# A four-stage transformer kernel on eight cores: an earlier weight stream, moved negations, and the last five outputs of the cross attention scaled by ScalarE

## The chip, the cores and the metric

The program runs on the 8 cores of one Trainium2 chip. Each core computes 2 of the 16 batch entries and exchanges nothing with the others. The metric is the device time in microseconds (us) of the slowest core. Three runs of the kernel before took 416.2, 416.3 and 416.85 us (median 416.3).

## What is computed

`x` is (16, 128, 256), `ctx` is (16, 128, 256). Four residual layers follow each other:

```python
x = x + L0_xattn(layernorm(x), ctx, ctx, gamma)   # 8 heads over the 128 channels, softmax over 256
x = x + L0_ffn(layernorm(x), ...)                 # 16 experts, top 4, clipped SwiGLU, hidden 256
x = x + L1_xattn(layernorm(x), ctx, ...)          # 16 heads of 128, 8 groups; keys of x and of ctx; rounded to fp8
x = x + L1_ffn(layernorm(x), ...)                 # causal attention (16 heads, 4 kv heads) + MoE, 8 experts, top 2
```

In `L1_xattn` each attention output is divided by `proj_smooth * in_scale` channel by channel, clamped, rounded to bf16 and then to fp8, and multiplied with `wproj`.

## The kernel before

One block per stage, written per engine, with semaphores between the engines; each engine runs its instructions strictly in the order written. In this text "VectorE" is DVE, "ScalarE" is ACT, "TensorE" is PE and "GpSimd" is POOL of the rows. The stages, with their part of the profiled span:

- **a**, `layer0_attention` (0 to 53 us): 16 steps (2 batches x 8 heads). TensorE makes scores, transposes probabilities and multiplies with values; VectorE the query, the minimum, the reciprocal; ScalarE the exponential; GpSimd scales the probabilities (L305).
- **b**, `moe` with 16 experts (53 to 130 us), one weight chunk per step. Each step is 24 matmuls of `project` (L623) and 12 of `down` (L660), two steps later. Between the last steps `ContextHeads.fill` (L848) makes the keys and values of `ctx` in eight fills, f = 0 to 7; ScalarE copies them out (`evacuate`, L857).
- **c**, `CrossTokens` and `attention` with `CrossForm` (130 to 266 us): a norm, eight scaled copies of the tokens (L1046), their rounding on VectorE, upper and lower bf16 parts (L1055, L1073), then 16 steps u (8 groups x 2 batches).
- **d**, `attention` with `CausalForm` (266 to 342 us): 8 steps.
- **e**, the second `moe` (342 to 415 us): 16 steps.

**Weights.** `Weights` streams 60 chunks through 16 slots. A chunk n is loaded by GpSimd's queue as an upper bf16 part (`load`, L191); another engine writes its negative into the lower part (`negate_on_vector`, L196, in stage a; `negate`, L205, on ScalarE afterwards); then GpSimd issues a DMA that adds the float32 chunk to it (`lower`, L214), so upper plus lower is the weight. `fetch(n)` is `lower(n)` and `load(n + 4)`. `lower(n)` waits until chunk n is negated; `negate(n)` waits until its upper part has landed; a load waits until the chunk 16 places before is used up. Chunks 0 to 15 belong to b, 16 to 19 to the `ctx` keys, 20 to 35 to c, 36 to 43 to d, 44 to 59 to e. In what follows U(n) and L(n) are the landing of the upper and of the lower part.

**Order of the work.** `ticks(steps, stages, tail, early)` writes software-pipelined code: at tick t it calls each stage function with step t minus its lag, in the order of the list; a hand-written `tail` replaces the last ticks. `BEFORE` (8) is how many fetches stage a does, and sets which chunk ScalarE negates at which step: in stage b it negates chunk 9 + u in step u. `LOADS`, `LOWERS`, `NEGATES` are the tables for c, d and e. In the block of `after_moe` ScalarE alternates evacuations of the fills with four negations:

```python
for f in range(5):
    self.evacuate(act, f)
    if f < self.CHUNKS:
        w.negate(act, FIRST + f + w.BEFORE + 1)
```

The block behind it on ScalarE makes the eight token copies (L1046), which VectorE waits for. In the steps of c, `smoothed` (L1524) on VectorE multiplies the output O(u) out of PSUM into the one buffer `y`; five rounding steps (L975 to L979) turn it into `cat`, which `out_proj` (L1352) uses. `weighted(u + 1)` (L1337) may overwrite O only when `smoothed(u)` has read it. In d, `scores` adds the causal mask by a matmul of `identb` and `mask` (L1318) after each of the four score matmuls (L1315), and GpSimd adds the two rotary halves (`rotate`, L1236) after the planned weight DMAs of the step.

Of the kernel before, what the change touches and what calls it, by code (L numbers as in the profile page):

```python
# [17 lines left out]
P = 128  # L18
# [22 lines left out]
class Kernel:  # L41
# [22 lines left out]
    def load_small(self):  # L64
# [14 lines left out]
        def _(sp):  # L79
# [54 lines left out]
class Weights:  # L134
# [10 lines left out]
    BEFORE = 8  # L145

    LOADS = {
        "c": {**{u: [32 + u] for u in range(4)}, **{u: [27 + u] for u in range(9, 16)}},
# [4 lines left out]
        "c": {**{u: [28 + u] for u in range(8)}, 13: [36], 14: [37], 15: [38]},  # L153
# [4 lines left out]
        "c": {**{u: [29 + u] for u in range(7)}, 11: [36], 12: [37], 13: [38], 14: [39], 15: [40]},  # L158
# [80 lines left out]
def layer0_attention(k: Kernel, w: Weights, scope):  # L239
# [31 lines left out]
    def _(pool):  # L271
# [16 lines left out]
        pool.wait_ge(k.ctx_hi, 1)  # L288
        pool.tensor_tensor(k.ctx2[:, 1], k.ctxT[:], k.ctx2[:, 0], ALU.subtract).then_inc(k.ctx_lo, 1)
# [3 lines left out]
        w.load(pool, 0)  # L293

# [24 lines left out]
    def _(dve):
# [47 lines left out]
        def negate(u):  # L367
            if u % 2 == 0:
                w.negate_on_vector(dve, u // 2)
        ticks(STEPS, [(-1, measure), (-1, query), (0, minimum), (1, reciprocal), (1, cross_scales), (3, negate),  # L370
                      (5, update)])
        w.negate_on_vector(dve, w.BEFORE)

    @block.scalar
    def _(act):
        act.wait_ge(k.ctxT_in, 16)
        act.activation(k.ctx2[:, 0], k.ctxT[:], ACT.Copy).then_inc(k.ctx_hi, 1)
# [17 lines left out]
        ticks(STEPS, [(1, exps), (3, evacuate)])  # L395
# [69 lines left out]
def moe(k: Kernel, w: Weights, m: Moe, buf: MoeBuffers, scope, src, src_ok, out=None, beside=None):  # L465
# [357 lines left out]
class ContextHeads:  # L823
# [836 lines left out]
```

## Time and profile before

| | value |
|---|---|
| runs | 416.2, 416.3, 416.85 us |
| the profiled execution's own time | 416.76 us |
| its span on the slowest core (core 0) | 414.9 us; the other cores 411.7 to 414.3 us |
| busy share of the span | TensorE 87%, weight loads 67%, VectorE 68%, ScalarE 60%, GpSimd 41% |
| chain that ended last, by engine | TensorE 30%, VectorE 21%, "issue" 20%, GpSimd 12%, DMA 10%, ScalarE 6% |
| mean granted TensorE clock | 0.963 on core 0; dies 0.958 and 0.960 |

All times in the prediction are of core 0 of this one execution, counted from the start of its span; 1.9 us lie outside the span, and the execution is 0.5 us above the median.

### The profile page before, as it was taken

How to read it: one execution, taken by the hardware profiler on the slowest of the kernel's cores; microseconds unless marked ns; L12 is line 12 of the kernel's file. 1: busy time of each engine (PE TensorE's matmuls, PEld its weight loads, DVE VectorE, ACT ScalarE, POOL GpSimd, SP SyncE). 2: the span in 40 equal slices, each digit the busy share in tenths (PEclk: the TensorE clock that was granted, in tenths of full speed). 3: DMA queues.
4: the chain of work that ended last, by engine and by line, in shares of the span. 5: the costliest groups of instructions: out<-in, count | busy, mean ns of one | idle time of the engine just before them, and what ended most of it. 6: DMA issues, size and time to landing. Idle time of an engine off the chain costs nothing.

```text
span 414.9 us, 7925 instructions; the slowest of 8 cores (411.7 to 414.9 us)
## 1 busy us (share of the span) xinstructions
PE 359.2 (87%) x2711; PEld 280.1 (67%) x2720; DVE 283.4 (68%) x863; ACT 249.3 (60%) x585; POOL 170.4 (41%) x232
## 2 busy tenths in 40 slices
PE   7699989999999346989999988757899878999996
PEld 3365458888774025888888876425667656888885
DVE  4399588988894086699999999653546636444444
ACT  3555537555555567998779985045777744854321
POOL 4977824223243405565445653344474411420000
PEclk9999999999999958899999999896999998999999
DMA  4999999999999985675343472819999907699000
GB/s 85 121 154 155 162 156 160 158 153 156 156 159 162 158 128 68 76 94 57 32 65 62 65 99 47 126 9 149 156 153 154 146 12 115 93 156 133 2 2 26
DMA packets 20952, 44.81 MB, mean 108 GB/s; under 512 B 4384, under 2 KB 5424, under 8 KB 20912
## 3 DMA queue, kind: packets, MB, share of 16 engines
q0 software_dynamic: 17280, 43.00, 72.2%
q1 hardware_dynamic: 3632, 1.31, 1.6%
q8 instruction: 22, 0.36, 0.3%
q14 instruction: 18, 0.15, 0.1%
HBM read 87.03 MB, written 0.26 MB: 210 GB/s over the span
## 4 chain that ended last, share of the span: by engine, by line
PE 30%; DVE 21%; issue 20%; POOL 12%; DMA 10%; ACT 6%; DVEq 0%; POOLq 0%; ACTq 0%
PE ps L623 12%; PE ps L660 4%; DVE ca_nq L1485 4%; POOL ca_rstd L1228 4%; DMA w_lower<-in_b_w 4%; DMA w_upper<-in_c_w 4%; DVE ca_stats L1459 3%; POOL w_lower L214 3%; PE ps L1352 2%; DMA w_upper<-in_b_w 2%; PE ps L1315 2%; POOL w_upper L191 2%; DVE ca_y L1524 2%; PE ps L1294 2%; PE ps L433 1%
## 5 line engine op out<-in xcount | busy, mean ns | idle before, releaser
L205 ACT ACTIVATE w_lower<-w_upper 128x1536 bf16<-128x1536 bf16 (+2 forms) x51 | 68.8, 1355 | 32.8 <-DMA w_upper<-in_c_w 17.4
L623 PE MATMUL ps<-m_XT,w_upper 128*128 128x256 bf16 x512 | 87.0, 275 | 0.5 <-DVE m_XT L714 0.5
L623 PE MATMUL ps<-m_XT,w_lower 128*128 128x256 bf16 x256 | 70.5, 275 | 0.0
L623 PEld LDWEIGHTS ps<-m_XT,w_upper 128*128 128x128 bf16 x512 | 50.4, 99 | 7.5 <-DVE m_XT L714 1.1
L660 PE MATMUL ps<-w_upper,m_hT 128*128 128x256 bf16 x256 | 43.6, 272 | 2.4 <-DVE x L809 2.1
L1294 PE MATMUL ps<-w_upper,ct_xs 128*128 128x256 bf16 (+1 forms) x256 | 37.1, 261 | 2.3 <-DVE ct_xs L1073 2.3
L660 PE MATMUL ps<-w_lower,m_hT 128*128 128x256 bf16 x128 | 34.9, 272 | 0.0
L788 DVE TENSOR_TENSOR m_hT<-m_hid,m_hT 128x512 bf16<-128x512 f32 x32 | 22.1, 690 | 18.0 <-ACT m_hT L584 17.9
L214 POOL DMA_DIRECT2D w_lower<-in_e_w x16 | 15.2, 949 | 45.0 <-ACT w_lower L205 45.0
L1228 POOL TENSOR_TENSOR ca_rstd<-ca_var,half 128x6 f32<-128x6 f32 x16 | 21.7, 1355 | 22.5 <-DVE ca_var L1477 22.5
L1416 ACT ACTIVATE ca_qk<-ps,cs_hw 128x256 f32<-128x256 f32 (+1 forms) x64 | 27.9, 539 | 4.7 <-PE ps L1307 4.7
L1208 POOL TENSOR_TENSOR ca_prob<-ca_prob,ca_rsum 128x512 f32<-128x512 f32 x16 | 16.8, 1050 | 33.4 <-DVE ca_rsum L1517 33.4
L1294 PE MATMUL ps<-w_lower,ct_xs 128*128 128x256 bf16 (+1 forms) x128 | 30.4, 260 | 0.0
L660 PEld LDWEIGHTS ps<-w_upper,m_hT 128*128 128x128 bf16 x256 | 24.3, 98 | 7.9 <-issue 2.6
L1294 PEld LDWEIGHTS ps<-w_upper,ct_xs 128*128 128x128 bf16 x256 | 24.3, 104 | 6.3 <-DVE ct_xs L1073 1.9
L623 PEld LDWEIGHTS ps<-m_XT,w_lower 128*128 128x128 bf16 x256 | 25.3, 99 | 3.1
L1405 ACT ACTIVATE ca_prob<-ps,ca_nmax 128x128 f32<-128x128 f32 x64 | 22.9, 380 | 7.1 <-DVE ca_nmax L1510 6.7
L783 DVE TENSOR_TENSOR m_hid<-ps,m_sig 128x512 f32<-128x512 f32 x16 | 11.1, 691 | 22.8 <-ACT m_sig L576 22.7
L214 POOL DMA_DIRECT2D w_lower<-in_b_w x16 | 14.6, 914 | 28.2 <-ACT w_lower L205 24.2
L584 ACT ACTIVATE m_hT<-m_hid 128x512 bf16<-128x512 f32 x32 | 19.8, 620 | 8.3 <-DVE m_hid L783 7.0
L576 ACT ACTIVATE m_sig<-ps 128x512 f32<-128x512 f32 x16 | 9.6, 598 | 24.0 <-PE ps L623 23.8
L214 POOL DMA_DIRECT2D w_lower<-in_c_w x16 | 14.3, 896 | 18.3 <-ACT w_lower L205 18.3
(234 smaller groups left out, 963.5 us busy)
## 6 DMA issues: line engine op xcount, KB each, us to landing
w_upper<-in_b_w POOLq DMA_DIRECT2D x16, 384.0 KB, 13.6
w_lower<-in_b_w POOLq DMA_DIRECT2D x16, 384.0 KB, 14.0
w_upper<-in_e_w POOLq DMA_DIRECT2D x16, 384.0 KB, 10.3
w_lower<-in_e_w POOLq DMA_DIRECT2D x16, 384.0 KB, 9.5
w_upper<-in_c_w POOLq DMA_DIRECT2D x16, 320.0 KB, 13.6
w_lower<-in_c_w POOLq DMA_DIRECT2D x16, 320.0 KB, 11.8
w_upper<-in_d_w POOLq DMA_DIRECT2D x4, 384.0 KB, 6.2
w_lower<-in_d_w POOLq DMA_DIRECT2D x4, 384.0 KB, 7.1
```

What stands on the lines that cost most here:

```text
L205: act.activation(self.parts[1][:, s, cols], self.parts[0][:, s, cols], ACT.Copy, scale=-1.0).then_inc(self.negated, 1)
L214: pool.dma_start(self.parts[1][:, s, cols], self.chunks[n], accum_op=ALU.add).then_inc(self.lower_in[r], 16)
L584: act.activation(hT[:, s, 0].rearrange("p f t -> p (f t)"), hid[:, s, :], ACT.Copy).then_inc(h_hi, 1)
L623: mm = pe.matmul(GU[:, 2 * (u % 2) + half, blocks(f)], w.part(a, FIRST + u, at, at + P), XT[:, b, ch, :], start=(ch == 0 and (a, b) == PRO ...
L660: mm = pe.matmul(OUT[:, e % 2 * B + t, 0:D], hT[:, u % 2, b, f, t * P:(t + 1) * P], w.part(a, FIRST + u, at, at + D), start=(part == 0 and ...
L788: dve.tensor_tensor(hT[:, s, 1].rearrange("p f t -> p (f t)"), hid[:, s, :], hT[:, s, 0].rearrange("p f t -> p (f t)"), ALU.subtract).then ...
L1208: eng.tensor_tensor(prob[:, p], prob[:, p], rsum[:, p, :, None].to_broadcast([P, 4, P]), ALU.mult).then_inc(p_ok, 1)
L1228: pool.tensor_tensor(rstd[:, p, :], var[:, p, :], k.half[:, 0:NH], ALU.pow).then_inc(rstd_ok, 1)
L1294: mm = pe.matmul(QKV[:, bank, lo * P:hi * P], tokens(which, xpart, ch, b), weights, start=(ch == 0 and (wpart, xpart) == PRODUCTS[0]), sto ...
L1405: ins = act.activation(prob[:, p, h, :], S[:, h * P:(h + 1) * P], ACT.Exp, bias=nmax[:, p, h:h + 1], scale=-1.0, accum_out=sums[:, p, h:h ...
L1416: ins = act.activation(qk[:, p, a:b, :].rearrange("p h d -> p (h d)"), TQ[:, a // 4, a % 4 * P:(a % 4 + b - a) * P], ACT.Identity, bias=hw ...
L1485: ins = dve.tensor_scalar(nq[:, p, h, :], source(u, h), mv[:, p, h, 0:1], rstd[:, p, h:h + 1], ALU.subtract, ALU.mult)
```

## The change

It makes these edits at once:

1. `ctxT` is loaded by ScalarE's DMA queue instead of last but the small ones on the SyncE queue; its split into two bf16 parts moves from the start of stage a to its step 8.
2. Weight loads 0 and 1 are issued before the first value copies, 2 and 3 in ticks 0 and 1. `BEFORE` is 7: fetches and VectorE's negations in stage a come two ticks later, there are six fetches in it and one at the start of b, and VectorE does 8 negations instead of 9, the last before the last update of x. ScalarE negates chunk 8 + u in step u of b.
3. The four negations in `after_moe` move into `CrossTokens`: two behind the first four copies of L1055, two behind the last four.
4. From step 11 on (`DRAIN`) ScalarE makes the scaled output, four instructions of 128 columns with a scale pointer each, into two buffers that are the reinterpreted `qs`. VectorE's `smoothed` returns at once there.
5. In d one mask matmul of 512 columns opens the group of scores; GpSimd rotates before it does the weight DMAs.

```diff
-            sp.dma_start(self.ctxT[:], io["ctxT"]).then_inc(self.ctxT_in, 16)
...
+        @self.block.scalar
+        def _(act):
+            act.dma_start(self.ctxT[:], io["ctxT"]).then_inc(self.ctxT_in, 16)
...
-    BEFORE = 8
+    BEFORE = 7
...
-        pool.wait_ge(k.ctx_hi, 1)
-        pool.tensor_tensor(k.ctx2[:, 1], k.ctxT[:], k.ctx2[:, 0], ALU.subtract).then_inc(k.ctx_lo, 1)
...
         w.load(pool, 0)
+        w.load(pool, 1)
+        pool.wait_ge(k.ctxT_in, 16)
...
+            if u < 2:
+                w.load(pool, 2 + u)
+
         def fetch(u):
-            if u % 2 == 0:
-                w.fetch(pool, u // 2)
...
+            n = u // 2 - 1
+            if u % 2 == 0 and 0 <= n < w.BEFORE - 1:
+                w.fetch(pool, n)
...
         def negate(u):
-            if u % 2 == 0:
-                w.negate_on_vector(dve, u // 2)
+            n = u // 2 - 1
+            if u % 2 == 0 and 0 <= n < w.BEFORE:
+                w.negate_on_vector(dve, n)
+            elif u == STEPS - 1:
+                w.negate_on_vector(dve, w.BEFORE)
...
-        w.negate_on_vector(dve, w.BEFORE)
...
-                if f < self.CHUNKS:
-                    w.negate(act, FIRST + f + w.BEFORE + 1)
...
             for v in range(KINDS):
+                if v == N:
+                    heads.negate(act, 0)
+                    heads.negate(act, 1)
                 act.wait_ge(rounded, v // N + 1)
...
+            heads.negate(act, 2)
+            heads.negate(act, 3)
...
+        DRAIN = STEPS - 5
+        spare = [qs[:, p, 0:2, :].rearrange("p h d -> p (h d)").bitcast(BF16).rearrange("p (h q) -> p h q", h=4)
+                 for p in range(2)]
+        y_of = lambda u: spare[u % 2] if u >= DRAIN else y[:]
...
+        def smoothed_late(u):
+
+            if u < DRAIN:
+                return
+            c = group(u)
+            act.wait_ge(nq_dve, STEPS)
+            act.wait_ge(o_ok, u + 1)
+            act.wait_ge(cat_ok, u - 1)
+            for h in range(4):
+                ins = act.activation(y_of(u)[:, h, :], O[:, h * P:(h + 1) * P], ACT.Copy,
+                                     scale=k.cross.smooth[:, c * 4 + h:c * 4 + h + 1])
+            ins.then_inc(o_read, 1)
...
-            tail = [(exps, 1), (evac_qk, 0), (evac_prob, 2), (evac_prob, 1), (exps, 0), (evac_prob, 0)]
...
+            tail = [(exps, 1), (evac_qk, 0), (smoothed_late, 4), (evac_prob, 2), (smoothed_late, 3), (exps, 0),
+                    (evac_prob, 1), (smoothed_late, 2), (evac_prob, 0), (smoothed_late, 1), (smoothed_late, 0)]
...
         def smoothed(u):
+            if u >= DRAIN:
+                return
...
-            ticks(STEPS, [(0, fetch), (0, rotate(0)), (0, rotate(1))])
+            ticks(STEPS, [(0, rotate(0)), (0, rotate(1)), (0, fetch)])
...
+            if not cross:
+                pe.matmul(S, identb[:], mask[:].rearrange("p h k -> p (h k)"), start=True, stop=False,
+                          skip_group_check=True)
             for h in range(4):
                 mm = pe.matmul(S[:, h * P:(h + 1) * P], qk[:, u % 2, h, :], qk[:, u % 2, KHEAD[h], :],
-                               start=True, stop=cross)
-                if not cross:
-                    mm = pe.matmul(S[:, h * P:(h + 1) * P], identb[:], mask[:], start=False, stop=True)
+                               start=cross, stop=True, skip_group_check=not cross)
```

How the order moves at three places. First ScalarE between the last step of stage b and the first of c (`x_kv` the evacuated fills, `w_lower` a negation, `m_gate` the token copies, `ct_xs` the upper parts, `ca_qs` the first step of c). Before:

```order
L857 ACTIVATE x_kv<-ps 128x512
L205 ACTIVATE w_lower<-w_upper 128x1280
L857 ACTIVATE x_kv<-ps 128x512
L1039 UNCONDITIONAL_BRANCH
L1046 ACTIVATE m_gate<-ps,cs_norm 128x256 x8
L857 ACTIVATE x_kv<-ps 128x512 x3
L1055 ACTIVATE ct_xs<-ct_xq,cs_scale 128x256 x8
L1373 UNCONDITIONAL_BRANCH
L1389 ACTIVATE ca_qs<-ps 128x512
```

Now:

```order
L872 ACTIVATE x_kv<-ps 128x512 x5
L1055 UNCONDITIONAL_BRANCH
L1062 ACTIVATE m_gate<-ps,cs_norm 128x256 x8
L872 ACTIVATE x_kv<-ps 128x512 x3
L1074 ACTIVATE ct_xs<-ct_xq,cs_scale 128x256 x4
L208 ACTIVATE w_lower<-w_upper 128x1280 x2
L1074 ACTIVATE ct_xs<-ct_xq,cs_scale 128x256 x4
L208 ACTIVATE w_lower<-w_upper 128x1280 x2
L1399 UNCONDITIONAL_BRANCH
L1415 ACTIVATE ca_qs<-ps 128x512
```

The negations stood ahead of the token copies; now none does, and two of them stand right ahead of the first step's copy.

Second ScalarE at the end of c (`ca_prob` the exponentials, `ca_qk` the last keys and queries, `ca_probT` the transposed probabilities). Before:

```order
L1405 ACTIVATE ca_prob,ca_sums<-ps,ca_nmax 128x128 x4
L1416 ACTIVATE ca_qk<-ps,cs_hw 128x256 x2
L1416 ACTIVATE ca_qk<-ps,cs_hw 128x128 x2
L1429 ACTIVATE ca_probT<-ps 128x512 x2
L1405 ACTIVATE ca_prob,ca_sums<-ps,ca_nmax 128x128 x4
L1429 ACTIVATE ca_probT<-ps 128x512
```

Now:

```order
L1442 ACTIVATE ca_qk<-ps,cs_hw 128x256 x2
L1442 ACTIVATE ca_qk<-ps,cs_hw 128x128 x2
L1469 ACTIVATE ca_qs<-ps,cs_smooth_inv 128x128 x4
L1455 ACTIVATE ca_probT<-ps 128x512
L1469 ACTIVATE ca_qs<-ps,cs_smooth_inv 128x128 x4
L1431 ACTIVATE ca_prob,ca_sums<-ps,ca_nmax 128x128 x4
L1455 ACTIVATE ca_probT<-ps 128x512
L1469 ACTIVATE ca_qs<-ps,cs_smooth_inv 128x128 x4
L1455 ACTIVATE ca_probT<-ps 128x512
L1469 ACTIVATE ca_qs<-ps,cs_smooth_inv 128x128 x8
```

The scaled outputs 11 to 15 stand between the work that was there; the first is behind the last `ca_qk`.

Third GpSimd at the start of d (`da_nq` the rotary sum, `w_lower` and `w_upper` weight DMAs). Before:

```order
L1220 AFFINE_SELECT da_mask<-da_mask 128x128
L214 DMA w_lower<-in_d_wo 128x1024
L214 DMA w_lower<-in_d_w 128x1536
L191 DMA w_upper<-in_e_w 128x1536 x2
L1236 TENSOR_TENSOR da_nq<-da_ra,da_rb 128x512
L1236 TENSOR_TENSOR da_nq<-da_ra,da_rb 128x128
```

Now:

```order
L1245 AFFINE_SELECT da_mask<-da_mask 128x512
L1261 TENSOR_TENSOR da_nq<-da_ra,da_rb 128x512
L1261 TENSOR_TENSOR da_nq<-da_ra,da_rb 128x128
L217 DMA w_lower<-in_d_wo 128x1024
L217 DMA w_lower<-in_d_w 128x1536
L194 DMA w_upper<-in_e_w 128x1536 x2
```

The sum of a step no longer stands behind the step's four DMAs.

## Rows read from the trace of the kernel before

**Rows 1.** Timeline, 0 to 20 us: start us, length us, engine, line, operands [idle before <-releaser]
```profile
7.64 0.63 ACT L377 ACTIVATE ctx<-ctxT 128x512 bf16<-128x512 f32 x1 [5.62 <-DMA ctxT<-in_ctxT]
...
9.45 0.80 POOL L191 DMA_DIRECT2D w_upper<-in_b_w  x1
...
12.27 1.03 POOL L305 TENSOR_TENSOR a_prob<-a_prob,a_rsum 128x512 f32<-128x512 f32 x1
...
16.66 0.63 DVE L196 TENSOR_SCALAR w_lower<-w_upper 128x1536 bf16<-128x1536 bf16 x1 [4.99 <-DMA w_upper<-in_b_w]
...
17.68 1.13 PE L411 MATMUL ps<-ctxn,a_qm 128*128 128x256 f32 x4 [0.86 <-DVE a_qm L339]
```

**Rows 2.** Timeline, end of stage a and first matmul of b
```profile
42.94 1.13 PE L411 MATMUL ps<-ctxn,a_qm 128*128 128x256 f32 x4
...
58.13 0.39 PE L623 MATMUL ps<-m_XT,w_upper 128*128 128x256 bf16 x2 [0.28 <-DVE m_XT L714]
```

**Rows 3.** DMA issues: KB each, median us from issue to landing
```profile
ctxT<-in_ctxT SPq DMA_DIRECT2D x1, 256.0 KB, 4.1
```

**Rows 4.** The page's DMA issues, same columns
```profile
w_upper<-in_b_w POOLq DMA_DIRECT2D x16, 384.0 KB, 13.6
```

**Rows 5.** Chain that ended last, one step of a MoE stage: start us, us
```profile
385.23 2.62 PE ps L623 x24
387.85 1.31 PE ps L660 x12
```

**Rows 6.** Waits, 58 to 160 us: us in total, times, longest us
```profile
ACT w_lower L205 <- DMA w_upper<-in_c_w: 17.4, 9, 3.3
```

**Rows 7.** Timeline, 129 to 156 us, TensorE and ScalarE
```profile
129.45 0.59 PE L848 MATMUL ps<-w_upper,ctx 128*128 128x512 bf16 x2
...
133.12 0.77 PE L961 MATMUL ps<-ident,m_norm 128*128 128x128 f32 x4 [0.91 <-DVE m_norm L910]
...
141.41 1.27 ACT L205 ACTIVATE w_lower<-w_upper 128x1280 bf16<-128x1280 bf16 x1 [2.19 <-DMA w_upper<-in_c_w]
...
143.07 3.75 ACT L1046 ACTIVATE m_gate<-ps,cs_norm 128x256 bf16<-128x256 f32 x8
...
152.14 1.70 ACT L1055 ACTIVATE ct_xs<-ct_xq,cs_scale 128x256 bf16<-128x256 bf16 x4 [2.28 <-DVE ct_xq L979]
...
155.68 0.38 ACT L1396 ACTIVATE ca_kv<-ps 128x256 f32<-128x256 f32 x1 [1.35 <-PE ps L1294]
```

**Rows 8.** Timeline, tail of c and start of d, by engine
```profile
249.44 0.68 DVE L1524 TENSOR_TENSOR ca_y<-ps,cs_smooth_inv 128x512 bf16<-128x512 f32 x1
...
262.40 0.29 DVE L975 TENSOR_SCALAR ca_y<-ca_y 128x512 bf16<-128x512 bf16 x1
...
263.85 0.42 DVE L979 TENSOR_TENSOR ca_cat<-ca_y,ca_big 128x512 bf16<-128x512 f16 x1
...
250.94 1.73 ACT L1416 ACTIVATE ca_qk<-ps,cs_hw 128x256 f32<-128x256 f32 x4
...
270.39 1.51 ACT L1106 ACTIVATE dt_finT<-ps,s_d_chan 128x128 f32<-128x128 f32 x4 [10.48 <-PE ps L961]
```

**Rows 9.** Timeline of d: first rotary sum, first scores, one step
```profile
275.16 0.35 DVE L1501 TENSOR_TENSOR da_rb<-ps,s_d_sin 128x64 f32<-128x64 f32 x2
...
278.88 2.02 POOL L1236 TENSOR_TENSOR da_nq<-da_ra,da_rb 128x512 f32<-128x512 f32 x2
...
281.04 0.74 PE L1307 MATMUL ps<-ident,da_nq 128*128 128x128 f32 x5 [3.74 <-POOL da_nq L1236]
...
313.20 0.39 PE L1315 MATMUL ps<-da_qk 128*128 128x128 f32 x2
...
314.48 1.08 PE L1337 MATMUL ps<-da_probT,da_v 128*128 128x512 f32 x2
```

**Rows 10.** Windows: busy us per engine, then granted TensorE clock, DMA share, GB/s
```profile
120.00:129.00 9.00, 8.28 (x57) 5.30 (x56) 6.73 (x15) 5.04 (x7) 2.84 (x4) 1.00 1.07 158
...
282.00:285.00 3.00, 2.37 (x11) 2.18 (x12) 0.00 (x0) 2.90 (x4) 1.17 (x3) 0.50 1.05 159
```

More of the change, by code:

```diff
@@ L144 @@
     LEAD = 4
-    BEFORE = 8
+    BEFORE = 7
     LOADS = {
-        "c": {**{u: [32 + u] for u in range(4)}, **{u: [27 + u] for u in range(9, 16)}},
+        "c": {**{u: [31 + u] for u in range(5)}, **{u: [27 + u] for u in range(9, 16)}},
         "d": {-1: [43, 44], 0: [45, 46], 1: [47], 2: [48, 49], 3: [50], 4: [51], 5: [52], 6: [53], 7: [54]},
@@ L152 @@
     LOWERS = {
-        "c": {**{u: [28 + u] for u in range(8)}, 13: [36], 14: [37], 15: [38]},
+        "c": {**{u: [27 + u] for u in range(9)}, 13: [36], 14: [37], 15: [38]},
         "d": {-1: [39, 40], 0: [41, 42], 1: [43], 2: [44, 45], 3: [46], 4: [47], 5: [48], 6: [49], 7: [50]},
@@ L157 @@
     NEGATES = {
-        "c": {**{u: [29 + u] for u in range(7)}, 11: [36], 12: [37], 13: [38], 14: [39], 15: [40]},
+        "c": {**{u: [28 + u] for u in range(8)}, 11: [36], 12: [37], 13: [38], 14: [39], 15: [40]},
         "d": {0: [41, 42], 1: [43, 44], 2: [45], 3: [46, 47], 4: [48], 5: [49], 6: [50], 7: [51]},
@@ L306, in scale, with load, ctx_lower @@
                                ALU.mult).then_inc(prob_ok, 1)
+        def load(u):
+            if u < 2:
+                w.load(pool, 2 + u)
         def fetch(u):
-            if u % 2 == 0:
-                w.fetch(pool, u // 2)
-        def load(u):
-            if 1 <= u < w.LEAD:
-                w.load(pool, u)
+            n = u // 2 - 1
+            if u % 2 == 0 and 0 <= n < w.BEFORE - 1:
+                w.fetch(pool, n)
+        def ctx_lower(u):
+            if u == STEPS // 2:
+                pool.wait_ge(k.ctx_hi, 1)
+                pool.tensor_tensor(k.ctx2[:, 1], k.ctxT[:], k.ctx2[:, 0], ALU.subtract).then_inc(k.ctx_lo, 1)
         later = lambda u: root(u) if u else None
-        ticks(STEPS, [(0, value), (0, later), (2, scale), (0, load), (4, fetch)])
+        ticks(STEPS, [(0, value), (0, later), (2, scale), (0, load), (4, fetch), (2, ctx_lower)])
     @block.vector
@@ L367, in negate, with ctx_upper @@
         def negate(u):
-            if u % 2 == 0:
-                w.negate_on_vector(dve, u // 2)
+            n = u // 2 - 1
[3 more added lines that the diff above has]
+                w.negate_on_vector(dve, w.BEFORE)
         ticks(STEPS, [(-1, measure), (-1, query), (0, minimum), (1, reciprocal), (1, cross_scales), (3, negate),
                       (5, update)])
-        w.negate_on_vector(dve, w.BEFORE)
     @block.scalar
     def _(act):
-        act.wait_ge(k.ctxT_in, 16)
-        act.activation(k.ctx2[:, 0], k.ctxT[:], ACT.Copy).then_inc(k.ctx_hi, 1)
+        def ctx_upper(u):
+            if u == STEPS // 2:
+                act.wait_ge(k.ctxT_in, 16)
+                act.activation(k.ctx2[:, 0], k.ctxT[:], ACT.Copy).then_inc(k.ctx_hi, 1)
         def exps(u):
@@ L394, in evacuate @@
                            ACT.Copy).then_inc(evac_ok, 1)
-        ticks(STEPS, [(1, exps), (3, evacuate)])
+        ticks(STEPS, [(1, exps), (3, evacuate), (1, ctx_upper)])
     @block.tensor
@@ L528, in _ @@
             w.planned(pool, tag, -1)
+        else:
+            w.fetch(pool, w.BEFORE - 1)
         for g in range(B):
@@ L1189, in attention @@
         identb = sb("identb", [P, P], BF16)
-        mask = sb("mask", [P, P], BF16)
+        mask = sb("mask", [P, 4, P], BF16)
         rot_q, rot_k, cat_hi = k.sems(f"{tag}a", "rot_q rot_k cat_hi")
@@ L1533, in f @@
                     dve.wait_ge(*summed(u - 2))
-                ins = ROUND_FP8[step](dve, y[:], big[:], cat[:, u % 2, 0])
+                ins = ROUND_FP8[step](dve, y_of(u), big[:], cat[:, u % 2, 0])
                 ins.then_inc(*((cat_ok, 1) if step == 4 else (rounding, 1)))
```

7 lines of the change are left out of this document (5 added, 2 removed).

## The prediction, made before the changed kernel had run

> **What bounds the kernel now.** I read the timeline of the start first. TensorE needs the query of step 5 at 14 us, but VectorE, which makes it, stands at its first negation for 4.99 us until chunk U(0) lands; U(0) was issued at 9.45, because GpSimd's queue began only after `ctxT` had landed and been split [rows 1]. Behind it TensorE is the bound of stage a: from the scores at 17.68 to those ten steps on at 42.94 are 2.53 us a step [rows 1, 2].
>
> Then the chain that ended last, for a MoE step: 2.62 + 1.31 = 3.93 us of matmuls without a gap [rows 5]. Stage b should therefore take 16 x 3.93 = 62.9 us from 58.13, and with three fills at 1.3 (two rows of 0.59 and their weight loads) and 1.4 for biases it should end at 126.5 us, an estimate from these rows; it ends at 129.45 [rows 2, 5, 7]. The waits name the reason: ScalarE stood 17.4 us in nine waits for upper parts [rows 6], and the evacuations queue behind them. The stream of loads is loaded heavily: 13.6 us from issue to landing [rows 4].
>
> Between b and c the normalised tokens are transposed by 133.12 + 0.77 = 133.89, yet ScalarE starts the token copies at 143.07; it was in its four negations, each 1.27 us behind waits for DMA [rows 7]. That is 9.2 us in which nothing else sets the path. In c VectorE sets the pace, and its tail is a row of VectorE work without a gap from the scaled output 11 at 249.44 to the end of `cat` of step 15 at 263.85 + 0.42 = 264.27 [rows 8]. At the start of d TensorE waits 3.74 us for the rotary sum, which GpSimd starts at 278.88, though its inputs were there at 275.51; it was issuing four weight DMAs [rows 9].
>
> **The change part by part.** Times are in the execution of before, the sum against its own 416.76 us.
>
> *Start (edits 1, 2).* `ctxT` now comes beside `x` instead of behind it; it takes 4.1 us to land [rows 3]. Two queues that load at once share the engines: x may be up to 1.5 us late (its half of that landing, rounded down) or not at all; I take 0.4. The Trainium skill ("DMA: Bandwidth & Descriptors", "Queues, rings and completion order") says that each DMA engine alternates between the queues at packet granularity, which is sharing by halves; by that alone x would be late by the upper end. The first load no longer waits for `ctxT`; I put it at 6.0, between the work before it and the 7.64 of that landing, instead of 9.45, and VectorE negates two ticks later, when U(0) has landed. Step 5 is then bound by GpSimd's first scaling, at 12.27 now. Without the split of ctx on GpSimd (as L377's on ScalarE, 0.63 at least) and with the first load issued before `ctxT` is in, I put it at 10.0, 2.3 earlier. Then GpSimd's four scalings of 1.03 (L305) set when the buffers of step 5 come free, not VectorE's wait: 10.0 + 4 x 1.03 = 14.1, 3.6 earlier than 17.68 [rows 1]. Since TensorE paces the stage behind it, the lead is kept. VectorE's ninth negation, between the last update of x and the norm, leaves the path: -0.5, about the 0.63 of the same size of rows [rows 1]. **Stage a: -4.1** (bounds -2.5 and -5).
>
> *Stage b (edit 2).* ScalarE negates a chunk one older, in a stream issued 3.5 us earlier, for steps that come 4.1 earlier: net the chunk has 3.9 (a step) + 3.5 - 4.1 = 3.3 us more time. The longest wait was 3.3 [rows 6], so the stall of 2.9 us goes nearly away. I take **-2.4** (bounds 0, if the DMA rate is the limit, and -2.9). Next late would be ScalarE's evacuations, which are now behind nothing.
>
> *Between b and c (edit 3).* The copies follow the transposes at once: -9.2. The four negations come back behind L1055. ScalarE idled 2.28 us before the second four copies [rows 7], and two negations of 1.27 are 2.54: +0.3. The other two stand ahead of the first copy of step 0, +2.5; of that the wait of 1.35 us for TensorE before the `ca_kv` copy covers part [rows 7]. I take +1.6 (bounds 1.2, all of that wait, and 4, with chunk U(28) late as well). Sum 0.3 + 1.6 - 9.2 = **-7.3**. With both stages ahead c begins 4.1 + 2.4 + 7.3 = 13.8 us earlier (10 to 16). In c itself VectorE's work a step is the same, so nothing changes up to step 15.
>
> *Tail of c (edit 4).* This removes five VectorE rows of 0.68, 3.4 us together [rows 8], and puts 20 ScalarE instructions in their place. Their price is not in the trace for this shape exactly: L1106 does four of 128 columns out of PSUM, with two pointers, in 1.51 [rows 8]; a copy of 512 columns in one piece takes 0.63 [rows 1]. I take 1.4, close to the first, since the form is the same (bounds 1.3 and 1.51). The Trainium skill ("ScalarE: Activation LUTs", the section on what a table load costs) gives 186 ns + 0.833 ns a column, 93 ns a pointer, and 93 ns of overlap; from that an estimate of 1.27 for four, and 0.6 us less in the sum.
>
> More weighs where they stand. The first is behind `ca_qk` of step 15, which ends at 250.94 + 1.73 = 252.67 [rows 8] against 249.44 for VectorE now; there is one O in PSUM, so `weighted` of step 12 waits for it, and TensorE behind that. By the rows (weighted 1.08, L1337; transposes 4 x 0.15, from the five in 0.74; evacuation 0.6, near the 0.63 of L377; three rounding rows 1.0; minimum as long as the same read in L1524, 0.68; exponentials 1.4, as four rows with a pointer; scaling 1.03, L305):
> - scaled 11 ends 254.0; weighted 12 and transposes 13: 255.7; evacuation and scaled 12: 257.6;
> - three rounding rows and the minimum of step 15: 259.3; exponentials 15, evacuation 14 and scaled 13: 262.7;
> - rounding rows of 13, then the reciprocal 15, which stands behind them: 263.9; scaling on GpSimd 264.9; transposes 265.5, evacuation and scaled 14: 267.5;
> - weighted 15 and scaled 15: 270.0; five rounding rows, 1.9: 271.9.
>
> That is 7.6 behind 264.27; some overlaps of neighbours bring it to **+7.2** (bounds +4 and +9) [rows 1, 8, 9]. The queue matters, not the work: on each engine the next instruction stands behind one that waits for the other engine.
>
> *Stage d (edit 5).* GpSimd's sum can start at 275.51 instead of 278.88, -3.4 [rows 9], and the scores behind the gap of 3.74 us, which run at half clock up to 285 [rows 10], come back to full speed sooner, one more. The bigger mask costs GpSimd 0.3 more ahead of the clearing matmul. Now late is the negation on ScalarE that the DMAs wait for. One matmul of 512 columns takes the place of four of 128: the pace of a step's scores, 1.28 us from 313.20 to 314.48 [rows 9], becomes 4 x 0.15 to 4 x 0.22 and one of 0.21 to 0.39, between 0.9 and 1.27; -0.2 in five of the eight steps. The weight DMAs are issued some 2 us later behind the sum, in stages that have them early. **-5.0** (bounds -2 and -7).
>
> Stage e is TensorE's alone and unchanged: 0.
>
> **The sum:** -4.1 - 2.4 - 7.3 + 7.2 - 5.0 = -11.6: 416.76 becomes 405.2. The median of the runs is 0.5 us lower, so I forecast 404.9.
>
> **The rivals.**
> 1. *The tail costs nothing.* ScalarE idles 10.48 us there [rows 8]; if its slots fit between VectorE's, the five rows of 0.68 are saved: -3.4 in place of +7.2, and 394. Against it speaks the single O, and the order above. 0.08.
> 2. *The DMA stream ends stage b.* Landings take 13.6 us, and at the end of b the DMA engines are busy throughout, share 1.07 [rows 4, 10]; if the stream doesn't come 3.5 us earlier with its start, then the stall stays and the wait moves to the transition: -4.1 - 0 - 7.3 + 2 instead of -13.8, about -9.4, and the total 409.5. For it speaks the 17.4 us of waits [rows 6]; against it that they end as the stream catches up with stage b. 0.15.
> 3. *Slower: the clock.* In the tail TensorE now pauses several times for over a microsecond, and the pause of 3.74 us before 281.04 was followed by matmuls at a granted clock of 0.50, the lower of the two levels, 1.2 of 2.4 GHz [rows 9, 10]. Each us of full-speed matmuls at the lower level costs one more; from 11.6 us of such work on, two steps of d or three of e [rows 5], the whole gain is gone. At 16 us the time would be 421. Against: the warming matmuls at the end of c stay. 0.04.
> 4. *The change doesn't shift the start*, as x and the small loads (the scales of c, the bias of b) come late behind `ctxT`; -1 in place of -4.1: 408. 0.05; it lies in the range.
>
> **How the numbers follow.** The forecast's own case has 0.68; its range, from the bounds of the tail (-3.2, +1.8) and of d and the transition (3 either way), is 400 to 410. Rival 2 lies at 409.5, and I reach to 411; toward rival 1 I go to 398. About 0.8 us (0.2%) is what a measurement of this kernel can tell from no change. Faster 0.94, same 0.02, slower 0.04.
>
> **What would show it.** First weight load at 6 us, VectorE not waiting for U(0), first matmul of b at 54, the last at about 123; the token copies right behind the transposes, near 127; negations in two pairs behind them. Tail: from the minimum of step 14 to the last `cat` row 7 us longer than now (248.8 to 264.3), with waits of TensorE at L1363's first matmul for ScalarE. In d the sum right behind the last rotary product, and the wait before the first transposes near zero. Wrong would be: ScalarE waits on DMA as long as before in b, rows of 128 columns under 0.3 us, a last `cat` less than 4 us late, or a granted clock well under the present one in d.

## The result and the profile after

The changed kernel took 415.0 us (median of 20 runs, 413.48 to 416.38) against 416.43 us for the kernel before on the same chips: a ratio of 0.997, 95% interval 0.9959 to 0.9982. It is faster by 0.3%, where 2.7% had been forecast, and it lies outside the forecast's range. The profiled execution took 413.48 us, the lowest of its 20, so a difference of the two profiles (3.3 us) shows about 2 us more than the medians (1.4 us) do.

Some executions are slower because half of the cores run at a lower clock; ratios leave them out, and in the one job that had only such (`ctxT` on the SyncE queue, the old ticks, and the first measurement of the two kernels with the early memset) the kernels are read on the undisturbed cores 4 to 7, against the same cores of the changed kernel, and their times are not used.

Where the time went stands in the first rows of a few lines in the timeline, read on every core of both profiled executions and averaged over the eight:

| event | before | changed | shift | this stretch alone | forecast for it |
|---|---|---|---|---|---|
| first matmul of b | 58.4 | 55.6 | -2.8 | -2.8 | -4.1 |
| last `down` matmul of b ends | 128.9 | 126.0 | -2.9 | -0.1 | -2.4 |
| token copies of c start | 142.0 | 130.4 | -11.6 | -8.7 | -9.2 |
| first copy of step 0 of c (`ca_qs`) | 152.7 | 147.9 | -4.8 | +6.8 | +1.9 |
| minimum of step 14 | 247.5 | 242.3 | -5.2 | -0.4 | 0 |
| last `cat` row ends | 263.0 | 265.3 | +2.4 | +7.5 | +7.2 |
| first matmul of e | 345.2 | 342.3 | -2.9 | -5.2 | -5.0 |
| last `down` matmul of e ends | 409.9 | 406.7 | -3.2 | -0.3 | 0 |

The tail of c, d and the token copies came as forecast; the start, stage b and above all the first step of c didn't. The 0.3 us of e are no work of the edits. The granted clock is the share of TensorE's full clock (1.00 and 0.50 are its two levels, 2.4 and 1.2 GHz). Stage e takes 63.4 us on cores that are granted 1.00 throughout it (three in the changed kernel's profile, one before) and 64.6 to 65.1 us on the others, which begin it at 0.50.

The rows below are of the changed kernel's slowest core, core 2. First the timeline of the start, GpSimd, VectorE and TensorE:

```profile
5.06 0.57 POOL L289 TENSOR_TENSOR a_rstd<-a_rstd,half 128x1 f32<-128x1 f32 x1
8.42 1.33 POOL L194 DMA_DIRECT2D w_upper<-in_b_w  x2 [2.79 <-DMA ctxn<-in_ctx]
...
12.28 1.03 POOL L308 TENSOR_TENSOR a_prob<-a_prob,a_rsum 128x512 f32<-128x512 f32 x1
...
4.01 0.43 DVE L335 BATCH_NORM_STATS2 a_stats<-x 128x6 f32<-128x256 f32 x1 [2.87 <-DMA x<-in_x]
...
18.09 0.54 DVE L199 TENSOR_SCALAR w_lower<-w_upper 128x1536 bf16<-128x1536 bf16 x1
...
7.24 5.55 PE L424 MATMUL ps<-ctxn,a_qm 128*128 128x256 f32 x16 [2.14 <-DMA ctxn<-in_ctx]
...
16.24 1.13 PE L424 MATMUL ps<-ctxn,a_qm 128*128 128x256 f32 x4
```

The first load goes out at 8.42, not at 6.0 (mean of the cores 7.9, before 9.5): ahead of it GpSimd waits for `x` and `ctx`, which now land later beside `ctxT`; VectorE reads the first `x` 1.1 us later than before (mean 4.1 against 3.0). Four loads instead of two stand ahead of the first scaling, which on this core starts at 12.28, where it started before [rows 1]; over the cores it is 11.7 against 12.3. The reciprocal that this scaling needs is done at 10.6 on average (before 9.5), so the 10.0 of the forecast was out of reach by the late `x` alone. VectorE's first negation no longer waits for U(0) (18.09). The scores of step 5 come at 16.24 against 17.68, over the cores 2.4 us earlier, and with the negation that left the path (0.4) that is the 2.8 of the table.

The stream of loads can be read in the issues and landings. Averaged over the cores, the upper part of chunk 24 is issued at 111.6 and lands at 124.9, against 110.5 and 123.6 before: 1.3 us later, not 3.5 earlier. Counted from the first matmul of b, its load goes out 56.0 us after it instead of 52.2, and those 3.8 us are about one step of b (3.93). So the chunk that ScalarE negates in the last step (23 now, 24 before) lands 65.2 us after the first matmul of b in both kernels: it has no more time than before.

Nor did TensorE's stall shrink. Within b it is idle for 1.3 us, mean of the cores, before and now; core 0, from which the prediction took its 2.9 us, has 2.3 before, the most of the eight. Core 3 has 0.6 in both kernels, stays at granted clock 1.00 and takes 68.8 and 68.9 us from the first matmul to the last, near the 68.4 of the sum. The other cores take up to 71.5 and 72.2: they wait longer, and three in each profile begin b at granted clock 0.50 (the slowest core of the changed kernel until 59.4).

Then the timeline from stage b to c, ScalarE, GpSimd and TensorE, and the windows of the same stretch (columns as in [rows 10]):

```profile
132.64 3.76 ACT L1062 ACTIVATE m_gate<-ps,cs_norm 128x256 bf16<-128x256 f32 x8 [1.14 <-PE ps L977]
...
139.27 2.48 ACT L208 ACTIVATE w_lower<-w_upper 128x1280 bf16<-128x1280 bf16 x2
141.72 1.70 ACT L1074 ACTIVATE ct_xs<-ct_xq,cs_scale 128x256 bf16<-128x256 bf16 x4
143.33 2.41 ACT L208 ACTIVATE w_lower<-w_upper 128x1280 bf16<-128x1280 bf16 x2
150.18 0.60 ACT L1415 ACTIVATE ca_qs<-ps 128x512 f32<-128x512 f32 x1 [4.45 <-PE ps L1319]
...
140.90 0.90 POOL L217 DMA_DIRECT2D w_lower<-in_c_w  x1 [9.63 <-ACT w_lower L208]
...
145.98 0.84 POOL L1240 MEMSET ca_zeros<- 128x512 bf16 x1
...
146.92 0.58 PE L1277 MATMUL ps<-ca_zeros 128*128 128x512 bf16 x1 [10.50 <-POOL ca_zeros L1240]
147.30 0.63 PE L1319 MATMUL ps<-w_upper,ct_xs 128*128 128x256 bf16 x2
```

```profile
133.00:141.00 8.00, 3.42 (x16) 1.37 (x14) 6.14 (x14) 8.00 (x17) 0.10 (x1) 1.00 0.42 70
141.00:147.00 6.00, 0.08 (x1) 0.10 (x1) 2.36 (x5) 4.74 (x7) 4.94 (x8) 0.53 0.53 61
```

This is the wait that took the place of the one removed. The token copies start right behind the transposes (132.64, 143.07 in [rows 7]), and the two negations at 139.27 wait for nothing. But GpSimd's next fetch adds the float32 part of the chunk that they make. It stands 9.63 us for them, and the clearing of `ca_zeros` stands behind three such fetches. TensorE needs those zeros for its first matmul of c and waits 10.5 us. Its first rows run at the lower clock level (granted 0.50 from 147 to 150), though that was so before too (0.50 from 153 to 156, core 0). The DMA engines are half idle (share 0.42 and 0.53), and ScalarE, done at 145.74, waits 4.45 us for TensorE.

The tail of c, ScalarE, then VectorE and TensorE; the first row of VectorE is the minimum of step 14, the last the end of `cat` of step 15:

```profile
247.56 0.83 ACT L1442 ACTIVATE ca_qk<-ps,cs_hw 128x128 f32<-128x128 f32 x2
248.25 1.18 ACT L1469 ACTIVATE ca_qs<-ps,cs_smooth_inv 128x128 bf16<-128x128 f32 x4
...
252.01 1.14 ACT L1469 ACTIVATE ca_qs<-ps,cs_smooth_inv 128x128 bf16<-128x128 f32 x4
...
256.63 1.16 ACT L1469 ACTIVATE ca_qs<-ps,cs_smooth_inv 128x128 bf16<-128x128 f32 x4
...
261.37 1.14 ACT L1469 ACTIVATE ca_qs<-ps,cs_smooth_inv 128x128 bf16<-128x128 f32 x4
...
244.55 0.69 DVE L1551 TENSOR_REDUCE ca_nmax<-ps 128x4 f32<-128x512 f32 x1 [0.27 <-PE ps L1343]
249.46 0.29 DVE L991 TENSOR_SCALAR ca_qs<-ca_qs 128x512 bf16<-128x512 bf16 x1 [4.22 <-ACT ca_qs L1469]
...
253.18 0.30 DVE L991 TENSOR_SCALAR ca_qs<-ca_qs 128x512 bf16<-128x512 bf16 x1 [1.76 <-ACT ca_qs L1469]
...
257.82 0.29 DVE L991 TENSOR_SCALAR ca_qs<-ca_qs 128x512 bf16<-128x512 bf16 x1 [2.30 <-ACT ca_qs L1469]
...
262.54 0.29 DVE L991 TENSOR_SCALAR ca_qs<-ca_qs 128x512 bf16<-128x512 bf16 x1 [2.13 <-ACT ca_qs L1469]
...
266.51 0.42 DVE L995 TENSOR_TENSOR ca_cat<-ca_qs,ca_big 128x512 bf16<-128x512 f16 x1
...
249.57 0.67 PE L1363 MATMUL ps<-ca_probT,ca_kv 128*128 128x256 f32 x2 [3.53 <-ACT ca_qs L1469]
```

Before, on core 0, the minimum of step 14 was at:

```profile
248.83 0.69 DVE L1510 TENSOR_REDUCE ca_nmax<-ps 128x4 f32<-128x512 f32 x1 [0.27 <-PE ps L1315]
```

From there to the end of `cat` it took 15.4 us; now it takes 22.4 (means 15.5 and 23.0). VectorE, without a gap there before [rows 8], now waits ahead of five groups of rounding rows (4.22, 1.76, 2.30, 2.13 and 0.66 us, 11.1 in all). ScalarE's four instructions take 1.14 to 1.19 us together, where the sum had 1.4. The estimate from the Trainium skill ("ScalarE: Activation LUTs", "What ACT_TABLE_LOAD costs") was 1.27 (its figures give 1.26) and the nearer one. It makes little difference to the outcome, since what costs is the waits of the queue. Behind TensorE's pause of 3.53 us the granted clock is 0.50 from 250.6 to 254.0. Seven of the eight cores have such a stretch in the tail, and none had one before or has one with edit 4 undone; what it costs is part of the 7.5 us and not separated.

The start of d, GpSimd, TensorE and ScalarE:

```profile
277.08 1.68 POOL L1261 TENSOR_TENSOR da_nq<-da_ra,da_rb 128x512 f32<-128x512 f32 x2 [3.42 <-DVE da_rb L1542]
...
280.65 0.39 PE L1340 MATMUL ps<-da_mask,da_identb 128*128 128x512 bf16 x1 [0.86 <-ACT da_qk L1448]
280.88 1.05 PE L1343 MATMUL ps<-da_qk 128*128 128x128 f32 x8
...
290.05 1.48 ACT L208 ACTIVATE w_lower<-w_upper 128x1536 bf16<-128x1536 bf16 x1 [3.46 <-DMA w_upper<-in_e_w]
```

The rotary sum no longer waits behind DMAs, and the granted clock from 282 to 285 is 1.00 where it was 0.50 [rows 10]. The lower level is not gone: on seven of the cores it comes some 12 us later, on this one from 295.0 to 298.4. What is late next is the landing of chunk 45, on which ScalarE waits 3.46 us (3.3 to 4.4 over the cores, where before no negation of d waited).

### The profile page after: what moved, and what is told of

Read it like the earlier page. It is cut to its first block and busy times, and to the rows that moved or that the text cites. A ratio compares the mean times of both kernels' runs of the same rounds, so it can differ in the third digit from the quotient of the medians.

```text
span 411.3 us, 7901 instructions; the slowest of 8 cores (408.2 to 411.3 us)
## 1 busy us (share of the span) xinstructions
PE 357.6 (87%) x2696; PEld 280.3 (68%) x2696; DVE 279.0 (68%) x857; ACT 256.1 (62%) x606; POOL 170.3 (41%) x232
## 5 line engine op out<-in xcount | busy, mean ns | idle before, releaser
L638 PE MATMUL ps<-m_XT,w_upper 128*128 128x256 bf16 x512 | 88.4, 278 | 0.3 <-DVE m_XT L729 0.3
L208 ACT ACTIVATE w_lower<-w_upper 128x1536 bf16<-128x1536 bf16 (+2 forms) x52 | 70.1, 1357 | 24.6 <-DMA w_upper<-in_c_w 7.9
L1319 PE MATMUL ps<-w_upper,ct_xs 128*128 128x256 bf16 (+1 forms) x256 | 36.1, 257 | 0.0
L217 POOL DMA_DIRECT2D w_lower<-in_e_w x16 | 14.2, 889 | 37.6 <-ACT w_lower L208 34.5
L1431 ACT ACTIVATE ca_prob<-ps,ca_nmax 128x128 f32<-128x128 f32 x64 | 22.9, 379 | 8.7 <-DVE ca_nmax L1551 8.4
L798 DVE TENSOR_TENSOR m_hid<-ps,m_sig 128x512 f32<-128x512 f32 x16 | 11.1, 691 | 22.2 <-ACT m_sig L591 22.1
## 6 DMA issues: line engine op xcount, KB each, us to landing
w_upper<-in_e_w POOLq DMA_DIRECT2D x16, 384.0 KB, 10.6
```

The costliest lines, as they stand in the source:

```text
L208: act.activation(self.parts[1][:, s, cols], self.parts[0][:, s, cols], ACT.Copy, scale=-1.0).then_inc(self.negated, 1)
L217: pool.dma_start(self.parts[1][:, s, cols], self.chunks[n], accum_op=ALU.add).then_inc(self.lower_in[r], 16)
L638: mm = pe.matmul(GU[:, 2 * (u % 2) + half, blocks(f)], w.part(a, FIRST + u, at, at + P), XT[:, b, ch, :], start=(ch == 0 and (a, b) == PRO ...
L1319: mm = pe.matmul(QKV[:, bank, lo * P:hi * P], tokens(which, xpart, ch, b), weights, start=(ch == 0 and (wpart, xpart) == PRODUCTS[0]), sto ...
L1431: ins = act.activation(prob[:, p, h, :], S[:, h * P:(h + 1) * P], ACT.Exp, bias=nmax[:, p, h:h + 1], scale=-1.0, accum_out=sums[:, p, h:h ...
```

## The experiments

Four kernels each undid one edit; the others followed from what they and the trace showed. Chips differ by about 0.4%, so kernels of different groups are compared by their ratio to the kernel before on the same chip (0.997 for the changed one), and a difference of ratios is given as us of 416.4.

**Edit 4 undone.**

```diff
-        DRAIN = STEPS - 5
+        DRAIN = STEPS
```

> The changed kernel with edit 4 undone alone (VectorE scales all 16 outputs again). My theory: the queue places of the scaled outputs on ScalarE cost 6.9 us between the minimum of step 14 and the last cat row (15.4 before, 22.3 changed), and d passes it on. So that stretch is 15 to 16 us again and the time falls by 6 to 7 us from the changed kernel's 415.0, to 408 to 409. Rival: stage d waits for the upper part of chunk 45 anyway, so the end of c is covered; then the stretch shrinks but the time falls by 2 us at most, to 413 or more.

Measured: 408.4 us, ratio 0.981 (0.978 to 0.984), faster than both kernels. From the minimum of step 14 (first row) to the last `cat` row it takes 15.5 us (mean of the cores) against 23.0, and d still waits for chunk 45:

```profile
241.68 0.69 DVE L1551 TENSOR_REDUCE ca_nmax<-ps 128x4 f32<-128x512 f32 x1 [0.27 <-PE ps L1343]
...
256.74 0.42 DVE L995 TENSOR_TENSOR ca_cat<-ca_y,ca_big 128x512 bf16<-128x512 f16 x1
...
282.51 1.48 ACT L208 ACTIVATE w_lower<-w_upper 128x1536 bf16<-128x1536 bf16 x1 [4.56 <-DMA w_upper<-in_e_w]
```

That wait is 4.56 us on this core and 3.7 on average, against 3.6 in the changed kernel: the DMAs are issued behind the sum and came earlier with it. The stretch from the last `cat` row to e grows from 77.0 to 78.1 us, so d gives back 1.1. The rival falls: by the ratios edit 4 costs 6.8 us.

**Edit 3 undone** (the `negate` back in the loop of `after_moe`, none in `CrossTokens`).

> The changed kernel with edit 3 undone alone (the four negations stand among the evacuations again, ahead of the token copies). My theory: in the changed kernel the stream of chunks is later than before, so the fourth of these negations ends near 144.5 and the copies start there, the first step of c near 155 instead of 150.2: the time is 4 to 6 us above the changed kernel, 419 to 421. Rival: the gain of the copies (10.4 us) is lost entirely by other waits at the first step and the place of the negations is worth nothing: 414.5 to 415.5.

Measured: 417.8 us, ratio 1.0045 (1.0023 to 1.0066), so the edit is worth 3.1 us, between the two. The copies start at 139.0 (mean), 8.6 us later, but the first copy of step 0 comes at 149.7 against 147.9: `ca_zeros` is cleared at 136.8 and holds nothing up. Of the 8.6 us that the edit gains at the copies, 6.8 are lost at the first step, and the fetches ahead of the clearing of `ca_zeros` are my next suspect.

**Edits 1 and 2 undone** (the kernel before with edits 3 to 5).

> The kernel before with edits 3, 4 and 5 only, so old start and old order of fetches in stage a. My theory: stage b starts 2 us later and ends 1.3 us later than in the changed kernel and nothing else moves, since the negations behind the copies no longer wait for a landing: 416 to 417. Rival: the later stream of chunks in the changed kernel costs it 4 to 5 us behind stage b too, which its earlier start hides; then this kernel is no slower than the changed one, 412 to 415.

Measured: 417.5 us, ratio 1.0047 (1.0025 to 1.0069); b starts 3.1 us later than in the changed kernel and ends 2.5 us later; the first copy of c is 2.5 later, the last `cat` row 2.1, the end of e 2.4. By the ratios the new start is worth 3.2 us, a little more than the 2.4 at the end of e, and nothing behind b pays it back. The rival falls. Here b takes 69.8 us and TensorE is idle in it for 0.7, less than in either kernel; why the old stream does better beside the moved negations is not shown.

**Edit 5 undone**, whole, and its order on GpSimd alone:

```diff
-            ticks(STEPS, [(0, rotate(0)), (0, rotate(1)), (0, fetch)])
+            ticks(STEPS, [(0, fetch), (0, rotate(0)), (0, rotate(1))])
```

> The changed kernel with edit 5 undone alone (four mask matmuls of 128 columns, and the rotary sum behind the weight DMAs). My theory: the stretch from the last cat row to the first matmul of e, 82.6 us before and 76.5 changed, goes back to 82 to 83 and the time rises by 5 to 6 us, to 420 or 421. Rival: d got shorter because it starts with its weights further landed after the longer tail of c, not by edit 5; then the stretch stays under 79 and the time at 415 to 417.

Measured: 419.4 us, ratio 1.008 (1.0057 to 1.0102), 4.6 us above the changed kernel. From the last `cat` row to e it takes 82.0 us, as before (82.3), against 77.0. The edit made the gain.

> The changed kernel with only the GpSimd order of edit 5 undone: the rotary sum is behind the weight DMAs again, the one mask matmul stays. Undoing both cost 4.4 us. My theory: most of the gain of d is the order, 3.4 to 4 us, and the mask matmul gives 0.5 to 1; the time is 418 to 419. Rival: the pace of d's eight steps is TensorE's, so the mask matmul is the larger part, and this kernel is at 415.5 to 417.

Measured: ratio 1.0109 (1.0074 to 1.0144), from two executions of 422.5 us against 417.9 for the kernel before on that chip. That is slower than both expectations, and its interval overlaps that of the whole edit undone, so the time can't divide the gain. The stretch from the last `cat` row to e can: 80.8 us. So of 5.0 us the order of the queue is worth 3.8 and the single mask matmul 1.2 (4.3 and 1.3 on cores 4 to 7, where the granted clock was the higher). That is the first theory's division, shown in the trace and not in the time.

**The early memset.** `heads.fetch` 1 to 3 move from `double_norm` behind the memset of `ca_zeros`:

```diff
         pool.memset(zeros[:], 0.0).then_inc(consts, 1)
+        if cross:
+            for i in range(1, heads.CHUNKS):
+                heads.fetch(pool, i)
```

> The changed kernel, with GpSimd clearing ca_zeros before the fetches 1 to 3 of the ctx heads instead of behind them. My theory: the first step of c lost 5 us more than forecast because TensorE's clearing matmul waits for that memset, which stands in GpSimd's queue behind fetches that wait for the moved negations. So the first copy of c (147.9 us, mean of the cores) comes at 143.6 to 145, limited by the two negations ahead of it, and the time is 3 to 4 us below the changed kernel's 415.0, at 411 to 412. Rival: the chunks of c are then late (the DMA engines stood still while the fetches waited), so the first steps give it back: the first copy comes earlier, the third minimum does not, and the time stays at 414 to 415.

> The changed kernel with GpSimd clearing ca_zeros ahead of the fetches of the ctx heads, timed again, since the die of cores 0 to 3 was disturbed in its first job. On the undisturbed cores 4 to 7 of that job the first copy of c came 4.7 us earlier and the last cat row 3.7 us. If that is its worth, the time is 411 to 412; by the rival it stays at 414 to 415.

The texts stand for two measurements of one kernel. In the first the first copy on cores 4 to 7 came 4.7 us earlier and the last `cat` row 3.7. In the second, timed at 416.5 us against 418.0 for the kernel before, the ratio is 0.9958 (0.9933 to 0.9982), which is the rival's outcome. The timeline of its core 4 around the first step of c, GpSimd, TensorE and ScalarE:

```profile
130.41 0.52 POOL L1237 MEMSET ca_zeros<- 128x512 bf16 x1
140.24 0.90 POOL L217 DMA_DIRECT2D w_lower<-in_c_w  x1 [9.32 <-ACT w_lower L208]
...
137.35 0.38 PE L1277 MATMUL ps<-ca_zeros 128*128 128x512 bf16 x1 [1.58 <-ACT x_kv L872]
...
145.00 0.57 ACT L1415 ACTIVATE ca_qs<-ps 128x512 f32<-128x512 f32 x1
145.47 0.36 ACT L1422 ACTIVATE ca_kv<-ps 128x256 f32<-128x256 f32 x1
148.91 1.27 ACT L208 ACTIVATE w_lower<-w_upper 128x1280 bf16<-128x1280 bf16 x1 [3.07 <-DMA w_upper<-in_c_w]
```

The clearing matmul no longer waits for GpSimd, and the first copy stands right behind the negations. From the last `ct_xs` row to that copy it takes 2.2 us instead of 6.7: the place of the memset is shown as the cause of 4.5 of the 6.8 us. The rival has a share: the load of chunk 28, issued only behind the stalled fetch, holds ScalarE for 3.07 us, and by the minimum of step 1 the lead is 3.0 us (22.9 against 25.8 from the last `ct_xs` row). It stays 3.0 to the last `cat` row. The time moved less than that, by 0.1% (0.5 us) in the ratio with an interval of 0.2% on either side. In this profile b and e each took some 1.5 us longer than in the changed kernel's, at a lower granted clock: 0.93 to 0.94 in b on cores 0 to 3, against 0.98 to 1.00 there. The edit touches neither stage. So the 3.0 us are shown in the trace of c, and not in the time.

> The same with edit 4 undone too. My theory: the two are in places of their own and add up, so it is 3 to 4 us below the kernel with edit 4 undone alone (408.4), at 404.5 to 405.5. Rival: as for the kernel without the second edit, 407.5 to 408.5.

> The same with edit 4 undone too, timed again. If the two add up: 404.5 to 405.5. If they share a wait: 407 to 408.5.

From the first measurement, the last `cat` row comes at 255.6 on cores 4 to 7, 2.7 us ahead of the kernel with edit 4 undone alone. The second: 408.1 us, ratio 0.9764 (0.9734 to 0.9793), from three executions, the fastest version of this study. On the changed kernel's chip that ratio would be 406.6, between the two expectations. Beside edit 4 undone alone (0.9806) the memset brings 0.4%, 1.7 us, with intervals that overlap: likely a gain, and not shown by the time.

**`ctxT` on the SyncE queue again**, the rest as changed.

> The changed kernel with ctxT on the SyncE queue again, behind x and ctx. My theory: x and ctx land 1.2 us earlier, the first scores come at 5.4 instead of 6.66 and the first weight load goes out as much earlier; the values wait for ctxT, which lands at 7.6 as before, and the first scaling of GpSimd is not later than now. The first matmul of b comes 1 us earlier and the time falls by 0.5 to 1.5 us. Rival: the second load and the values stand behind ctxT on GpSimd, so that the start is not earlier, and the time is within 0.5 us of 415.0.

On cores 4 to 7 the first scores come 1.1 us earlier, as expected, but the first matmul of b comes at 56.6, 1.0 us later than changed. The four cores disagree (57.9, 55.0, 57.6, 56.0), and cores 0 to 3, in spite of their lower clock, begin b 0.6 us earlier; over all eight it is 0.2 later. So the expected gain of 1 us didn't come: `x` 1.1 us earlier doesn't start b earlier. Whether the early `ctxT` gains anything is not shown.

**Fetches and VectorE's negations at their old ticks**, the rest as changed.

> The changed kernel with the fetches and the negations of VectorE in stage a at their old ticks, two earlier. My theory: the two ticks made every chunk land some 5 us later than with the early loads alone, and that kept the stall of TensorE at the end of stage b. With the old ticks chunk 8's upper part lands near 53 instead of 57.8, VectorE waits 2 to 3 us for U(0) again and b begins 1 to 2 us later, but b takes 68.5 to 69 us instead of 70.4; the time is between 414 and 416. Rival: the DMA engines, busy throughout b, set the landings, not the issue; then b takes 70.4 us from its later start and the time is 416 to 417.

On cores 4 to 7 b starts 1.7 us later, VectorE waits 1.4 us for U(0) again, and b takes 70.2 us from its first matmul to its last, 70.3 in the changed kernel. That is the rival's number. TensorE's idle time in b does fall there, from 1.4 to 0.6 us, but b isn't shorter by it. (The landings that this text and the next quote for the changed kernel, 57.8 and some 131, are of chunks 9 and 25. Its U(8) lands at 50.8 on average and its U(24) at 124.9.)

**The old numbers of fetches and negations** (BEFORE 8), with the early memset and edit 4 undone.

> The kernel without edit 4 and with the early memset, and in stage a and b the old numbers of fetches and negations (BEFORE 8, their old ticks, the old tables) while the queue of ctxT, its split in step 8 and the early loads stay. My theory: ScalarE negating one chunk older a step makes GpSimd issue every load one step of b (3.9 us) later, and that took back what the older chunk gave; so here U(24) lands 5 to 7 us earlier than in the changed kernel, near 125, the first matmul of b comes 1 to 2 us later, and the first steps of c lose nothing to late chunks: between 404 and 406, no worse than the kernel with BEFORE 7. Rival: the DMA engines are busy throughout b and set the landings, so the chunks come no earlier and only the later start of b remains: 406 to 407.5.

This kernel is slower than both expectations: 409.9 us, ratio 0.980 (0.977 to 0.983), three executions each, about 1.5 us above the one with 7, with overlapping intervals. U(24) lands at 122.4 (mean) against 124.8 in the kernel with 7, although b begins 2.5 us later: 4.8 us earlier as counted from the first matmul of b. So the stream did follow the issue. But b takes 71.4 us against 72.0 for its neighbour in the same job (70.0 and 70.8 on cores 4 to 7; cores 0 to 3 run it at a lower granted clock in both), and TensorE is idle in it for 0.8 us against 0.9. The rival's reason is wrong (the chunks do come earlier) and so is mine: b gains less than 1 us when they come earlier. The later fetches in a are what edit 2 gets most of its start from: b begins 2.5 us later without them.

## Why the prediction was wrong

It failed by 10.1 us. By its steps:

- *Start, -4.1 forecast, -2.8 measured.* The step that failed is the first load at 6.0 and, from it, the first scaling at 10.0. GpSimd's waits for `x` and `ctx` stand ahead of the load, which went out at 7.9 (mean); with the reciprocal done at 10.6 and four loads in front of it the scaling came at 11.7, 0.6 earlier instead of 2.3. What I read rightly: VectorE's wait for U(0) is gone, and the negation behind the last update too. The late `x` was under-priced (1.1 us against 0.4 in the sum, inside its bound, which by the half of 4.1 that it names is 2.0 and not 1.5), but with `ctxT` back on its old queue b began no earlier.
- *Stage b, -2.4 forecast, -0.1 measured.* Two things. The stall was read as 2.9 us from one core's end against an ideal sum (whose terms add to 126.3, not 126.5); TensorE is idle in b for 2.3 us on that core, the most of the eight, and for 1.3 on average, and still is. And the stream, called 3.5 us earlier, was 1.3 us later at chunk 24: the fetches stand two ticks later in a, and in b each load is issued behind ScalarE's negation, which now makes a chunk one older. The slack that this gave, one step, was taken back by the same step: the load goes out 3.8 us later, as counted from the start of b.
- *Copies of c, -9.2 forecast, -8.7 measured.* The mechanism and the size held.
- *The negations' new place, +1.9 forecast, +6.8 measured: the largest error.* I priced the four negations as work on ScalarE and asked only which of its gaps covers them. Their successors were on GpSimd: fetches waiting for them, and behind these the memset that TensorE's first matmul needs. Its place costs 4.5 us, as the early memset shows; the 2.2 that stay from the last `ct_xs` row to the first copy are the two negations ahead of it, near the 1.9 of the sum. The order rows in front of the prediction show ScalarE there and not GpSimd.
- *Tail of c, +7.2 forecast, +7.5 measured*, and +6.8 in the time when undone. Both the chain and its size held; only the price of the four scaling rows was high by 0.2 each time, against some waits that were longer.
- *Stage d, -5.0 forecast, -5.2 measured*, with the cause shown by undoing it; ScalarE's negation was late next, as forecast, and it waits for chunk 45.

Stretch by stretch the forecast was -11.6 (416.76 less that, less 0.5, is 404.7; the prediction's 404.9 is a slip of 0.2) and the profiles give -3.2; of the 8.4 us between, the first step is 4.9, stage b 2.3 and the start 1.3. The medians moved by 1.4 only, since the profiled execution of the changed kernel is its fastest; that is the rest, about 2 us.

Of the rivals, the second came true in stage b: the chunks had no more time and the stall stayed. Its reason, the rate of the DMA engines, did not: with the loads issued earlier again the chunks landed earlier. The third's pauses of TensorE in the tail did bring the lower clock level, but nothing near the 11.6 us of work that it needs. The fourth's late `x` was seen and didn't hold the start. None named GpSimd's queue.

What stays open: what sets the length of b beyond TensorE's idle time (1.3 of the 2.0 us between 70.4 and the 68.4 of the sum) and the lower clock at its start, which comes on some cores and not on others; and whether the early memset gives its 3.0 us of trace in a comparison on one quiet chip.

## What to carry to other kernels

When an instruction moves behind others on its engine, walk every queue that waits for it, and then what stands behind the waiting instruction there: here 4.5 us hung on a memset of 0.84 us that needed nothing. Work taken from a busy engine is no gain if it must come between two instructions of another in-order queue, each waiting for the first: 3.4 us of VectorE rows were removed and 11.1 us of waits put in, which made the tail 7.5 us longer. A load that is issued behind a step of its own consumer isn't made earlier by choosing an older chunk for that step. And one core is one sample: the slowest core's stall of 2.3 us was 1.3 on average, and a row of one core is best compared over all eight before it enters a sum.

## What the runs showed that I had not expected

The length of b hardly depends on a stream that lands 4.8 us earlier or later, as counted from its start. Within one execution it differs by more than any of the edits moved it: from 68.8 to 71.5 us over the cores before. And a hole in the issue comes back later, when it is no longer seen as such: GpSimd issued nothing from 131 to 140.2 us, and the load behind that pause, issued at 140.85 in the profile of the early memset, is the one whose landing ScalarE waits 3.07 us for, up to 148.91.
